# GRU message passing on four graphs per core: where the weight products are formed and how the candidate's two halves are added

### What is the reference?

```python
h = relu(layernorm(x))                      # x: 32 graphs x 256 nodes x 128 channels
A = (adj != 0)
h0 = h
for l in range(5):
    m   = h @ weight[l]
    agg = einsum('bij,bid->bjd', A, m)      # A^T m
    gi  = agg @ w_ih.T + b_ih               # i_r, i_z, i_n
    gh  = h @ w_hh.T + b_hh                 # h_r, h_z, h_n
    r, z = sigmoid(i_r + h_r), sigmoid(i_z + h_z)
    n   = tanh(i_n + r * h_n)
    h   = (1 - z) * n + z * h
x = x + h * mask
h = relu(layernorm(x))
x = x + (D^-1/2 adj D^-1/2) @ (h @ W) + bias
```

### What was edited?

U[1] to U[4] are now all formed by single fp32 products near the start, in PSUM banks that aren't in use yet. ScalarE copies each to SBUF (`u_raw`), and GpSimd splits it there. The split form and its operands are gone. r*(hn+b) is written in place over hn in PSUM, and `new_p` accumulates the input half onto it there; `add_in` is gone. Three banks ps_c take turns where ps_hn and the two ps_in were. Five warm-up products are gone, the loads come in another order, and the lists of all engines are written anew.

```diff
-            load_x(1)
-            load_x(2)
-            load_adj(0)
-            sp.dma_start(wf[:], w_first).then_inc(in_first, 16)
+            sp.dma_start(wf[:], w_first).then_inc(in_first, 16)
+            load_x(1)
+            sp.dma_start(wm[:], w_rest).then_inc(in_rest, 16)
+            load_adj(0)
+            load_x(2)
             load_adj(1)
             load_x(3)
             load_adj(2)
-            sp.dma_start(wm[:], w_rest).then_inc(in_rest, 16)
             load_adj(3)
...
-        u_bank = [ps_in[0], ps_t, ps_t, ps_t, ps_t]
+        c_bank = [ps_c[k % 3] for k in range(UNITS)]
+        u_bank = [ps_p[0], ps_p[1], ps_c[1], ps_c[2], ps_p[1]]
...
             def hn(k):
                 h_split(k)
-                if k:
-                    pe.wait_ge(rhn_done, k)
-                gate_h(ps_hn, 2, k, True).then_inc(hn_ready, 1)
+                if k == 1:
+                    pe.wait_ge(u_copied, 2)
+                if k == 2:
+                    pe.wait_ge(r_done, 2)
+                if k >= 3:
+                    pe.wait_ge(h_done, k - 2)
+                gate_h(c_bank[k], 2, k, True).then_inc(hn_ready, 1)
...
             def new_p(k):
-                if k == 1:
-                    pe.wait_ge(r_done, 1)
-                if k >= 2:
-                    pe.wait_ge(h_done, k - 1)
-                gate_p_hi(ps_in[k % 2], 2, k, True)
-                gate_p_lo(ps_in[k % 2], 2, k).then_inc(in_ready, 1)
+                pe.wait_ge(rhn_done, k + 1)
+                gate_p_hi(c_bank[k], 2, k, False, True)
+                gate_p_lo(c_bank[k], 2, k, True).then_inc(in_ready, 1)
...
-            warm_up(10); flip(0); warm_up(5); r_h(0); hn(0); z_h(0); flip(1); gather_hi(0)
-            gather_lo(0); unite(0); r_h(1); z_h(1); gather_hi(1); gather_lo(1); r_hi(0); r_lo(0)
-            flip(2); z_p(0); r_hi(1); new_p(0); gather_hi(2); r_lo(1); z_p(1); hn(1); gather_lo(2)
+            warm_up(10); flip(0); unite(0); hn(0); r_h(0); z_h(0); unite(1); unite(2); unite(3)
+            gather_hi(0); gather_lo(0); flip(1); unite(4); r_hi(0); z_p(0); gather_hi(1)
+            gather_lo(1); r_h(1); z_h(1); flip(2); r_lo(0); r_hi(1); z_p(1); hn(1); gather_hi(2)
...
-            def u_high(l):
+            def copy_u(l):                                                     # ScalarE
                 act.wait_ge(u_ready, l + 1)
-                nc.scalar.activation(u_hi[l][:], u_bank[l][:, 0:W3], ACT.Copy).then_inc(u_hi_done, 1)
+                nc.scalar.activation(u_raw[l][:], u_bank[l][:, 0:W3], ACT.Copy).then_inc(u_copied, 1)
...
             def candidate(k):
-                act.wait_ge(cand_done, k + 1)
-                a = ps_in[k % 2][:, 0:N]
+                act.wait_ge(in_ready, k + 1)
+                a = c_bank[k][:, 0:N]
                 nc.scalar.activation(a, a, ACT.Tanh, bias=b_ih[:, 2:3]).then_inc(n_done, 1)
...
-            v_high(); t_high(0); first_n_hi(0); first_n_hi(1); t_high(1); p_high(0); w_high(0)
-            u_high(0); norm1(2); sum_adj(0, 0); p_high(1); first_n_hi(2); reset_gate(0); t_high(2)
+            v_high(); t_high(0); first_n_hi(0); u_high0(); copy_u(1); first_n_hi(1); copy_u(2)
+            copy_u(3); p_high(0); t_high(1); copy_u(4); norm1(2); p_high(1); first_n_hi(2)
...
-                nc.vector.scalar_tensor_tensor(rhn[c][:], ps_hn[:, 0:N], b_hh[:, 2:3], r_g[c][:], ALU.add,
-                                               ALU.mult).then_inc(rhn_done, 1)
-
-            def add_in(k):
-                a = ps_in[k % 2][:, 0:N]
-                dve.wait_ge(in_ready, k + 1)
-                dve.wait_ge(rhn_done, k + 1)
-                nc.vector.tensor_tensor(a, a, rhn[graph(k)][:], ALU.add).then_inc(cand_done, 1)
+                a = c_bank[k][:, 0:N]
+                nc.vector.scalar_tensor_tensor(a, a, b_hh[:, 2:3], r_g[c][:], ALU.add, ALU.mult).then_inc(rhn_done, 1)
...
-            def w_low(part):
-
-                pool.wait_ge(w_hi_done, part + 1)
-                nc.gpsimd.tensor_tensor((wi_lo, wm_lo)[part][:], (w_ih_t, wm[:, P:])[part],
-                                        (wi_hi, wm_hi)[part][:].bitcast(F32), ALU.subtract).then_inc(w_lo_done, 1)
+            def u_high(l):                                                     # GpSimd
+                pool.wait_ge(u_copied, l)
+                nc.gpsimd.tensor_copy(u_hi[l][:], u_raw[l][:]).then_inc(u_hi_by_pool, 1)
+
+            def u_low(l):
+                pool.wait_ge(u_hi_by_pool, l)
+                nc.gpsimd.tensor_tensor(u_lo[l][:], u_raw[l][:], u_hi[l][:].bitcast(F32), ALU.subtract).then_inc(
+                    u_lo_by_pool, 1)
```

More of the change, by code:

```diff
@@ L83, in build @@
         p_hi, p_lo = per(B, "p_hi", [P, N], F32R), per(B, "p_lo", [P, N], F32R)
-        r_g, z_g, rhn, zh = (per(B, n, [P, N]) for n in ("r_g", "z_g", "rhn", "zh"))
+        r_g, z_g, zh = (per(B, n, [P, N]) for n in ("r_g", "z_g", "zh"))
         x2, x3, t2, h2 = per(B, "x2_", [P, N]), per(B, "x3_", [P, N]), sb("t2", [P, N]), per(B, "h2_", [P, N])
@@ L198, in keep_up @@
             def keep_up(count):
-                pe.wait_ge(rhn_done, UNITS)
+                pe.wait_ge(h_done, UNITS - 1)
                 for _ in range(count):
-                    nc.tensor.matmul(ps_hn[:, 0:P], warm[:], warm[:], start=True, stop=True)
+                    nc.tensor.matmul(ps_c[0][:, 0:P], warm[:], warm[:], start=True, stop=True)
             def unite(l):
@@ L209, in unite @@
                     pe.wait_ge(in_rest, 16)
-                    pe.wait_ge(t_lo, unite_after[l] + 1)
+                if l == 4:
+                    pe.wait_ge(u_copied, 1)
                 nc.tensor.matmul(u_bank[l][:, 0:W3], w, w_ih_t, start=True, stop=True).then_inc(u_ready, 1)
[L213 to L221, removed]
             def flip(k):
@@ L249, in gather_hi @@
                     pe.wait_ge(t_hi, k + 1)
+                if k == 0:
+                    pe.wait_ge(u_lo_done, 1)
                 if 1 <= k <= 2:
@@ L287, in gate_h, with gate_p_hi, gate_p_lo @@
                 return nc.tensor.matmul(o[:, 0:N], tile(v_hi, q), h_lo[c][:], start=False, stop=stop)
-            def gate_p_hi(o, q, k, start):
+            def gate_p_hi(o, q, k, start, onto=False):
                 l, c = layer(k), graph(k)
                 pe.wait_ge(p_hi_done, k + 1)
[L293 to L299, removed]
+                if k == 0:
+                    pe.wait_ge(u_hi_done, 1)
+                    pe.wait_ge(u_lo_done, 1)
+                elif c == 0:
+                    pe.wait_ge(u_lo_by_pool, l)
+                nc.tensor.matmul(o[:, 0:N], tile(u_hi[l], q), p_hi[c][:], start=start, stop=False,
+                                 skip_group_check=onto)
+                nc.tensor.matmul(o[:, 0:N], tile(u_lo[l], q), p_hi[c][:], start=False, stop=False,
+                                 skip_group_check=onto)
+            def gate_p_lo(o, q, k, onto=False):
                 pe.wait_ge(p_lo_done, k + 1)
-                return nc.tensor.matmul(o[:, 0:N], tile(u_hi[layer(k)], q), p_lo[graph(k)][:], start=False, stop=True)
+                return nc.tensor.matmul(o[:, 0:N], tile(u_hi[layer(k)], q), p_lo[graph(k)][:], start=False, stop=True,
+                                        skip_group_check=onto)
             def hn(k):
                 h_split(k)
-                if k:
-                    pe.wait_ge(rhn_done, k)
-                gate_h(ps_hn, 2, k, True).then_inc(hn_ready, 1)
+                if k == 1:
[5 more added lines that the diff above has]
+                gate_h(c_bank[k], 2, k, True).then_inc(hn_ready, 1)
             def r_h(k):
                 h_split(k)
+                if k == 1:
+                    pe.wait_ge(u_copied, 3)
                 if k >= 2:
-                    pe.wait_ge(r_done, k)
+                    pe.wait_ge(r_done, 1 if k == 2 else k)
                 gate_h(r_bank[k], 0, k, False)
@@ L322, in z_h @@
                 h_split(k)
+                if k == 1:
+                    pe.wait_ge(u_copied, 4)
                 if k >= 2:
@@ new lines, in _ @@
+            gather_hi(0); gather_lo(0); flip(1); unite(4); r_hi(0); z_p(0); gather_hi(1)
+            gather_lo(1); r_h(1); z_h(1); flip(2); r_lo(0); r_hi(1); z_p(1); hn(1); gather_hi(2)
+            gather_lo(2); r_lo(1); r_h(2); flip(3); new_p(0); r_hi(2); hn(2); r_lo(2); gather_hi(3)
+            new_p(1); gather_lo(3); z_h(2); z_p(2); flip(4); r_h(3); r_hi(3); hn(3); r_lo(3); z_h(3)
+            new_p(2); gather_hi(4); gather_lo(4); flip(5); z_p(3); new_p(3); r_h(4); r_hi(4)
+            gather_hi(5); gather_lo(5); r_lo(4); flip(6); hn(4); hn(5); z_h(4); z_p(4); gather_hi(6)
@@ new lines, in _ @@
+            r_h(5); r_hi(5); r_lo(5); z_h(5); flip(7); gather_lo(6); new_p(4); z_p(5); gather_hi(7)
+            new_p(5); r_h(6); r_hi(6); gather_lo(7); r_lo(6); hn(6); flip(8); z_h(6); z_p(6); hn(7)
+            r_h(7); flip(9); new_p(6); z_h(7); r_hi(7); gather_hi(9); gather_hi(8); r_lo(7)
```

(86 more changed lines are left out.)

93 lines of the change are left out of this document (33 added, 60 removed).

### What did one profiled run look like?

How to read it: one execution, slowest core, us unless ns; L and a number is a source line. 1 busy time by engine, 2 the same in 40 slices (tenths; PEclk the granted TensorE clock), 3 DMA queues, 4 the chain that set the end, 5 groups by cost and what they waited for, 6 DMA issues and landing times.

```text
span 80.2 us, 1916 instructions; the slowest of 8 cores (79.1 to 80.2 us)
## 1 busy us (share of the span) xinstructions
PE 74.6 (93%) x573; PEld 71.1 (89%) x573; DVE 62.8 (78%) x202; ACT 58.5 (73%) x165; POOL 45.4 (57%) x73
## 2 busy tenths in 40 slices
PE   4979799999999999999999999999999999999940
PEld 4969569989999999999999999999999999877720
DVE  0469789798798987799767879698879999997550
ACT  6123598979999996599867899897979456688410
POOL 4056267467994738146330666469673088785930
PEclk9999999999999999999999999999999999999997
DMA  0969999400000000000000000000000000000053
GB/s 23 198 154 282 306 301 353 152 12 0 0 4 0 0 0 12 0 0 0 0 0 8 0 0 0 0 4 0 0 8 0 0 0 0 0 8 0 0 179 82
DMA packets 2889, 4.19 MB, mean 52 GB/s; under 512 B 320, under 2 KB 1600, under 8 KB 2880
## 3 DMA queue, kind: packets, MB, share of 16 engines
q1 hardware_dynamic: 2736, 3.94, 17.0%
q10 hardware_dynamic: 144, 0.13, 0.5%
HBM read 3.55 MB, written 0.52 MB: 51 GB/s over the span
## 4 chain that ended last, share of the span: by engine, by line
PE 75%; DVE 9%; DMA 7%; issue 3%; SPq 2%; DVEq 0%
DMA adjs<-adj 7%; PE ps_p L257 6%; PE ps_p L267 5%; PE ps_t L240 5%; PE ps_p L363 4%; PE ps_in L296 3%; PE ps_in L301 3%; PE ps_in L297 3%; PE ps_hn L286 2%; PE ps_z L297 2%; PE ps_z L296 2%; PE ps_r L285 2%; PE ps_hn L285 2%; PE ps_r L297 2%; PE ps_r L296 2%
## 5 line engine op out<-in xcount | busy, mean ns | idle before, releaser
L833 POOL TENSOR_TENSOR zh<-z_g,h 128x256 f32<-128x256 f32 x20 | 14.9, 746 | 15.3 <-ACT z_g L487 15.2
L826 POOL TENSOR_TENSOR h_lo<-h,h_hi 128x256 fp32r<-128x256 f32 x16 | 11.7, 739 | 6.6 <-ACT h_hi L475 6.6
L630 DVE SCALAR_TENSOR_TENSOR rhn<-ps_hn,wr,r_g 128x256 f32<-128x256 f32 x20 | 9.5, 477 | 2.6 <-ACT r_g L481 1.8
L487 ACT ACTIVATE z_g<-ps_z,b_rz 128x256 f32<-128x256 f32 x19 | 9.0, 472 | 3.1 <-PE ps_z L301 2.7
L492 ACT ACTIVATE ps_in<-ps_in,wr 128x256 f32<-128x256 f32 x20 | 8.9, 446 | 2.1 <-DVE ps_in L637 1.9
L481 ACT ACTIVATE r_g<-ps_r,b_rz 128x256 f32<-128x256 f32 x19 | 9.0, 473 | 1.8 <-PE ps_r L301 1.8
L637 DVE TENSOR_TENSOR ps_in<-ps_in,rhn 128x256 f32<-128x256 f32 x20 | 8.6, 428 | 1.4 <-PE ps_in L301 0.8
L643 DVE SCALAR_TENSOR_TENSOR ps_in<-z_g,ps_in 128x256 f32<-128x256 f32 x19 | 8.1, 425 | 1.8 <-ACT ps_in L492 1.4
L471 ACT ACTIVATE p_hi<-ps_p 128x256 fp32r<-128x256 f32 x20 | 7.7, 383 | 1.6 <-PE ps_p L267 1.5
L257 PE MATMUL ps_p<-edge,n_hi 128*128 128x256 f32 x40 | 8.2, 287 | 0.6 <-DVE edge L589 0.4
L623 DVE TENSOR_TENSOR p_lo<-ps_p,p_hi 128x256 fp32r<-128x256 f32 x20 | 8.3, 415 | 0.4 <-ACT p_hi L471 0.3
(11 more groups left out here) (158 smaller groups left out, 258.6 us busy)
## 6 DMA issues: line engine op xcount, KB each, us to landing
adjs<-adj SPq DMA_DIRECT2D x4, 256.0 KB, 6.8
adjts<-adj_t SPq DMA_DIRECT2D x4, 256.0 KB, 7.4
xs<-x SPq DMA_DIRECT2D x4, 128.0 KB, 3.8
out<-y SPq DMA_DIRECT2D x3, 128.0 KB, 2.3
wf<-w_first SPq DMA_DIRECT2D x1, 256.0 KB, 6.0
wm<-w_rest SPq DMA_DIRECT2D x1, 256.0 KB, 7.0
wt<-w_tail SPq DMA_DIRECT2D x1, 196.0 KB, 7.3
wr<-w_recur SPq DMA_DIRECT2D x1, 195.0 KB, 2.7
```

The source lines that it names most:

```text
L487: nc.scalar.activation(z_g[graph(k)][:], z_bank[k][:, 0:N], ACT.Sigmoid, bias=b_rz[:, 1:2]).then_inc(z_done, 1)
L630: nc.vector.scalar_tensor_tensor(rhn[c][:], ps_hn[:, 0:N], b_hh[:, 2:3], r_g[c][:], ALU.add, ALU.mult).then_inc(rhn_done, 1)
L826: nc.gpsimd.tensor_tensor(h_lo[c][:], h[c][:], h_hi[c][:].bitcast(F32), ALU.subtract).then_inc(h_lo_done, 1)
L833: nc.gpsimd.tensor_tensor(zh[c][:], z_g[c][:], h[c][:], ALU.mult).then_inc(zh_done, 1)
```

### How fast was the old version?

| what | before |
|---|---|
| time, median of 3 (lowest to highest) | 81.85 us (81.81 to 82.48) |
| span of the profiled execution, slowest of 8 cores | 80.2 us (79.1 to 80.2) |
| busy: PE, VectorE, ScalarE, GpSimd | 74.6, 62.8, 58.5, 45.4 us |
| share of the chain that ended last: PE, VectorE, DMA | 75%, 9%, 7% |
| `add_in` on VectorE (L637) | 20 times, 428 ns each |
| `reset_h` on VectorE (L630) | 20 times, 477 ns each |
| granted TensorE clock, mean of each core | 0.991 to 1.000 |
| moved by DMA | 4.19 MB, nearly all of the input before 16 us |

### Faster or slower?

The edit saved 0.74% of the run time.

| | before | after |
|---|---|---|
| time, median of 15 runs | 81.84 us (81.65 to 82.48) | 81.25 us (81.07 to 82.48) |
| ratio, 95% interval | | 0.9926 (0.9902 to 0.9951) |
| span of the profiled execution, 8 cores | 79.1 to 80.2 us | 78.5 to 79.4 us |
| busy: PE, VectorE, ScalarE, GpSimd (page) | 74.6, 62.8, 58.5, 45.4 us | 74.3, 56.1, 57.7, 49.2 us |

The change makes the kernel 0.59 us faster, about half of the 1.15 us that were forecast. VectorE has 6.7 us less to do, TensorE only 0.3 us less.

The account below looks back on a forecast made before the run. TensorE was taken to bind the kernel from about 15 to 69 us: 2.2 + 0.66 us gone, against a 1.0 us later gather and 0.66 us for U[4], gain 1.2 us; predicted 80.7 us, 79.3 to 82.6 in 8 of 10 cases.

Parts of the forecast that it names:

- The likeliest case by the forecast: Whole kernel: faster by over 1%, given a chance of 0.58.
- The kernel is bound by TensorE; 20 additions off VectorE are worth almost nothing: From about 15 to 69 us: TensorE binds, so taking 20 `add_in` of 428 ns each off VectorE gains almost nothing.
- 2.2 us go out of the full stretch: TensorE's full stretch: one fp32 product of 0.66 us and three split ones of 0.5 us each leave it.
- U[0] goes into idle warm-up time, which frees another 0.66 us: Before the first gate products: U[0] moves into 1.28 us of idle warm-up ending at 6.93 us, freeing 0.66 us.
- the first gather is 1.0 us late: Front: first gather moves from 9.05 to 10.0 us, after nine gate products and three unites; loads give nearly the same time.
- The front gives some of it back through ScalarE's copies and the later x 2: Front, ScalarE busy 4.76 of 5 us from 10 to 15 us: copies of U and later x 2 cost some gain, unsized.
- One step off the last chain, about 0.2 us: End of the kernel: one VectorE step leaves the last chain, gaining about 0.2 us.
- `new_p` waits in most units, 83.5 us: TensorE's queue: `new_p` waits for r*(hn+b), 0.1 to 0.2 us over 20 units; with load-limited front 83.5 us; no separate chance.

### Why was the prediction right on the direction and too large on the size?

The forecast was 80.7 us, 1.15 us faster; measured were 81.25 us, 0.59 us faster (ratio 0.9926, 0.9902 to 0.9951). The likeliest case by the forecast, faster by over 1%, didn't come; the gain is 0.7%.

**Main cause.** The change takes hardly any work from TensorE, which binds the kernel; it moves it. From the first gate product to the second part (the normalisation and the last product with adj, behind the 20 units) TensorE has 59.29 us of work, 59.55 before, as the weight products went into the front in a two-pass form that costs 0.65 us each instead of 0.52 and only U[0]'s found room in warm-up time. Its waits in that stretch (what the distances between the starts of its products have beyond those that each kind keeps at full pace) are 1.87 us, 1.69 before. All these are means of the 8 cores. The stretch is 0.08 us shorter, it begins 0.11 us earlier, and the way from there to the last gather is 0.39 us shorter, 0.22 us of it because the last unit's addition is off that chain. That TensorE binds was shown by adding work: ten more products of 0.118 us made that stretch 1.19 us longer in the changed kernel and 1.18 us in the one before.

**"The kernel is bound by TensorE; 20 additions off VectorE are worth almost nothing."** Right. With the additions alone taken out of the kernel before, the stretch stayed (61.31 us against 61.24). The time fell by 0.24 us, which is not clear of noise (ratio 0.9938 to 1.0003), and the trace has 0.22 us of it in the end.

**"2.2 us go out of the full stretch"** and are a gain as far as the front doesn't take them back. Half right. TensorE binds against more work, but the other engines' lists come just behind. With those products taken out of the kernel before and nothing else, only 0.35 us of the stretch came back, and TensorE's waits from 15 to 60 us grew from 0.44 to 2.37 us, where a wait for p's low part on VectorE stands behind one of the removed products. In the changed kernel, which has the same 2.2 us less there, these waits are 0.74 us. Three banks, the removed addition and the new lists stand behind that together; with products and additions both taken out of the kernel before, and its banks and lists kept, the waits were still 2.03 us. Banks and lists weren't separated by a run.

**"U[0] goes into idle warm-up time, which frees another 0.66 us."** Right: with U[0] ahead of it the first gate product starts at 7.19 us, 7.30 us before.

**The step that failed: "the first gather is 1.0 us late".** It was 1.5 us late, 10.40 us against 8.90 on the mean of the cores. Two things were mis-sized. The idle time that the products were to fill was read from the slowest core of the profile, which waited 0.84 us before its first gather; the mean is 0.31 us. And the turn of graph 1's h, 0.22 us, stands before the first gather in the kernel before and behind it in the changed one; the sum left it where it was. Together these are 0.75 us of the 1.12 us by which the stretch fell short of the sum (1.2 us promised, 0.08 measured). The rest is waiting: 0.21 us stayed before the first gather, where the sum left none, and behind it the waits grew by 0.28 us; 0.1 us the other way is rounding and work. The sum also took the load of the first graph's edges for what could hold the gather besides the products. That load landed 1.0 us later (1.3 were forecast), at 8.6 us, and held nothing; what is done just ahead of the first gather is the mask that VectorE makes of these edges, at 10.28 us, 8.74 us before. Two gains that the sum had too small or not at all hide part of the shortfall, and that is luck: the end gave 0.39 us instead of 0.2, and the stretch begins 0.11 us earlier.

**"The front gives some of it back through ScalarE's copies and the later x 2."** The waits from the first gather to 15 us fell, from 0.54 to 0.16 us, so not there. They rose later, by 0.30 us from 15 to 60 us and by 0.36 us behind 60 us; what made those wasn't tried. But the front is tight on all its engines. The mask of graph 0 on VectorE is done 0.1 us before the first gather starts on seven of the eight cores; with all products for U[1] to U[4] taken out, the one core of the profiled execution that kept its clock had the same stretch (61.19 us), and with the mask made earlier besides and one product kept, the five cores that kept it had 61.3 to 61.7 us.

**"One step off the last chain, about 0.2 us."** Right for that step: with the additions taken out of the kernel before, the way from the first to the last gather of the second part fell from 6.93 to 6.71 us. The changed kernel has 6.54 us. Turning the last graph's first half before the output product of graph 0 makes 0.08 us of the rest (6.62 us with that order put back); 0.09 us stay open. What follows the last gather was not part of the sum; it took 4.04 us before and 4.15 us after in the profiled executions.

**The other side, "`new_p` waits in most units, 83.5 us".** It didn't come about: all waits of TensorE in the 45 us from 15 to 60 us are 0.74 us, and an extra wait of 0.1 us in each unit would be more than that. Nor did loads limit the front: the mask starts 0.6 to 1.6 us after its load has landed.

**What the forecast didn't have** was the clock. With the products for U[1] to U[4] left out TensorE stood idle for 1.9 to 2.3 us before the first gather. The granted clock then fell from 1.00 to 0.50, from the 2.4 GHz level to the 1.2 GHz one, on seven of eight cores, at 11.4 to 12.1 us, and was back at 1.00 between 14.8 and 15.5 us: 82.36 us, slower than with the products (ratio 1.0055 against before). The Trainium skill, TensorE: Matmul & The Clock Gate, "What's actually happening", says that the array's clock has these two levels and goes to the lower one when TensorE has been idle; the traces agree on seven cores, with a granted clock of 0.50 and then 1.00 again, while the eighth stayed at 1.00 after 1.9 us of idle time. The products thus have a second use in the front: they keep TensorE busy while the mask is made, and in the changed kernel the clock stayed at 1.00 there on all eight cores.

### What carries over to other kernels?

Before moving work out of a full stretch into idle time, measure the idle time on every core, by the distances between starts, and not on the slowest core of a profile nor by its busy share. A stretch can be bound by one engine against more work and give nothing for less, as the other engines' lists come just behind it: add a known amount of work and take the same away, and read both. Idle time of TensorE that gets filled is worth more than its length where the clock would have fallen.

### What did the runs show of the hardware?

- With the front's products left out the granted clock of TensorE fell to 0.50 on seven cores after an idle time of 1.9 to 2.3 us followed by short products and waits, and stayed at 1.00 on the eighth after 1.9 us. With the mask made earlier besides, it fell on all eight after 0.7 to 1.6 us. With one product kept it fell on three, after 0.0, 0.2 and 0.8 us before the first gather and short waits behind it. The length of that one idle time doesn't tell which cores fall.
- With all 8 cores at full pace for 50 us the granted clock stayed at 1.00 (means 0.991 to 1.000), and a product of 256 columns started every 0.118 us. The Trainium skill, TensorE: Matmul & The Clock Gate, Part 1 (The HAM clock gate), tells of a limiter that holds a die at 1.95 GHz once three of its cores run dense products; at that clock 256 columns alone would take an estimated 0.131 us. No run here shows it, and the measurement decides.
- The first warm-up passes started every 0.213 us and the later ones every 0.111 us. In the kernel before, the step came between 4.1 and 7.2 us, at another time on each core, while the granted clock of the profile's rows read 1.00 on both sides of it.
- In the changed kernel with one product and the mask ahead, a low part on VectorE with both operands in SBUF (`n_lo`) took 0.95 to 0.97 us on five of the cores, where it overlapped an addition of two tiles of the same size on GpSimd that had begun before it. On the two cores where `n_lo` began first, by 0.03 us, it took 0.42 us and GpSimd's addition 0.97 to 0.98 us instead of 0.72.
